# Retention: projection products and value products in two runs instead of interleaved

## What was changed

In each step, the products of the heads with v are no longer handed to `project` as filling; the projections are issued first, and then all of the products with the state and with v.

```diff
-                    small = numerators(s - 1) if s >= 1 else []
-                    for product in small[:-H]:
+                    project(min(s + 1, T - 1), "qk" if s < T - 1 else "vg")
+                    if 0 < s < T - 2:
+                        project(s + 1, "vg")
+                    for product in numerators(s - 1) if s >= 1 else []:
                         product()
-                    own = small[-H:]
-
-                    project(min(s + 1, T - 1), "qk" if s < T - 1 else "vg", own[:H // 2])
-                    if 0 < s < T - 2:
-                        project(s + 1, "vg", own[H // 2:])
-                    else:
-                        for product in own[H // 2:]:
-                            product()
                     for b in range(NB):
                         scores(s, b)
```

## What the kernel has to compute

```python
q = h @ q_w
k = h @ k_w * scaling
v = h @ v_w
g = h @ g_w
...
qk = jnp.einsum('bhsd,bhtd->bhst', qr, kr) * mask
denom = jnp.clip(jnp.abs(jax.lax.stop_gradient(jnp.sum(qk, axis=-1, keepdims=True))), 1.0, None)
qk = qk / denom
o = jnp.einsum('bhst,bhtd->bhsd', qk, v_h)
...
o = jax.nn.silu(g) * o
o = o @ out_w
```

## The kernel as it stood

| | us |
|---|---|
| median of 3 runs | 514.78 |
| range of the runs | 512.73 to 521.44 |
| profiled execution, first to last instruction (span) | 510.6 |
| TensorE matmuls busy | 476.8 (93%) |
| TensorE weight loads busy | 399.4 (78%) |
| VectorE busy | 276.2 (54%) |
| ScalarE busy | 217.9 (43%) |
| GpSimd busy | 171.9 (34%) |

### One profiled run, no edit

How to read it: one execution, slowest core, us unless ns; L and a number is a source line. 1 busy time by engine, 2 the same in 40 slices (tenths; PEclk the granted TensorE clock), 3 DMA queues, 4 the chain that set the end, 5 groups by cost and what they waited for, 6 DMA issues and landing times.

```text
span 510.6 us, 8500 instructions
## 1 busy us (share of the span) xinstructions
PE 476.8 (93%) x2698; PEld 399.4 (78%) x2698; DVE 276.2 (54%) x525; ACT 217.9 (43%) x410; POOL 171.9 (34%) x171
## 2 busy tenths in 40 slices
PE   3979999999999879999999779978999999999996
PEld 1768888888888757777876668966888888888885
DVE  4574555555555765455565433267555555555545
ACT  3754344334433244444453345536543344334431
POOL 3262222222222333555555449532222222222220
PEclk9998999999999989999999989999999999999999
DMA  8214343334347000000000001211153433243302
GB/s 252 73 46 143 98 134 97 111 90 134 100 120 230 25 12 0 2 1 1 1 1 1 22 12 51 70 34 41 47 164 87 132 117 99 84 132 120 95 22 82
DMA packets 43095, 39.34 MB, mean 77 GB/s; under 512 B 3824, under 2 KB 33792, under 8 KB 43072
## 3 DMA queue, kind: packets, MB, share of 16 engines
q1 hardware_dynamic: 42944, 38.90, 25.1%
q10 hardware_dynamic: 128, 0.13, 0.1%
HBM read 37.84 MB, written 1.18 MB: 76 GB/s over the span
## 4 chain that ended last, share of the span: by engine, by line
PE 80%; DVE 9%; POOL 4%; ACT 3%; issue 2%; SPq 1%; DMA 1%; DVEq 0%; ACTq 0%; POOLq 0%
PE ps L345 23%; PE ps L347 23%; PE ps L349 23%; PE ps L592 4%; PE ps L555 4%; POOL f L1240 2%; DVE y L870 1%; DVE stats L860 1%; DVE hT_lo L936 1%; DVE hid L932 1%; DMA raw_gu<-in_sWu 1%; DVE x L950 1%; ACT hT_hi L721 1%; DVE att L1030 1%; PE ps L583 1%
## 5 line engine op out<-in xcount | busy, mean ns | idle before, releaser
L936 DVE TENSOR_TENSOR hT_lo<-hid,hT_hi 128x512 fp32r<-128x512 f32 x88 | 78.6, 893 | 104.6 <-ACT hT_hi L721 104.6
L345 PE MATMUL ps<-yT_hi,gu_hi 128*128 128x512 f32 x320 | 129.0, 403 | 2.2 <-DVE yT_lo L884 1.5
L349 PE MATMUL ps<-yT_lo,gu_hi 128*128 128x512 f32 x320 | 127.6, 399 | 0.0
L347 PE MATMUL ps<-yT_hi,gu_lo 128*128 128x512 f32 x320 | 127.5, 399 | 0.0
L345 PE MATMUL ps<-d_hi,hT_hi 128*128 128x256 f32 x352 | 100.8, 286 | 3.9 <-DVE hT_lo L936 3.9
L347 PE MATMUL ps<-d_hi,hT_lo 128*128 128x256 f32 x352 | 100.1, 284 | 0.0
L349 PE MATMUL ps<-d_lo,hT_hi 128*128 128x256 f32 x352 | 100.0, 284 | 0.0
L1180 POOL TENSOR_TENSOR d_lo<-raw_d,d_hi 128x256 fp32r<-128x256 f32 x44 | 33.7, 766 | 143.0 <-ACT d_hi L690 142.9
L1173 POOL TENSOR_TENSOR gu_lo<-raw_gu,gu_hi 128x512 fp32r<-128x512 f32 x36 | 46.6, 1297 | 92.6 <-ACT gu_hi L684 92.6
L345 PEld LDWEIGHTS ps<-d_hi,hT_hi 128*128 128x128 f32 x352 | 67.6, 192 | 8.3 <-DVE hT_lo L936 5.0
L345 PEld LDWEIGHTS ps<-yT_hi,gu_hi 128*128 128x128 f32 x320 | 61.2, 191 | 14.2 <-issue 2.0
(11 more groups left out here) (125 smaller groups left out, 521.3 us busy)
## 6 DMA issues: line engine op xcount, KB each, us to landing
bc<-comb_T SPq DMA_DIRECT2D x64, 256.0 KB, 3.5
raw_gu<-in_Wg SPq DMA_DIRECT2D x32, 128.0 KB, 3.0
raw_gu<-in_Wu SPq DMA_DIRECT2D x32, 128.0 KB, 2.9
raw_d<-in_Wd SPq DMA_DIRECT2D x32, 128.0 KB, 2.0
x<-in_x SPq DMA_DIRECT2D x4, 256.0 KB, 3.8
cos_t<-in_cos_t SPq DMA_DIRECT2D x1, 1024.0 KB, 6.8
sin_t<-in_sin_t SPq DMA_DIRECT2D x1, 1024.0 KB, 8.9
raw_gu<-in_fc_w SPq DMA_DIRECT2D x8, 128.0 KB, 2.1
```

What stands on the lines that cost most here:

```text
L345: nc.tensor.matmul(dst, w_hi, m_hi, start=start, stop=False, skip_group_check=True)
L347: nc.tensor.matmul(dst, w_lo, m_hi, start=False, stop=False, skip_group_check=True)
L349: last = nc.tensor.matmul(dst, w_hi, m_lo, start=False, stop=stop, skip_group_check=True)
L936: nc.vector.tensor_tensor(hT_lo[:, j, h], hid[:, j], hT_hi[:, j, h].bitcast(F32), ALU.subtract).then_inc(hlo_done, 1)
```

## Expected

The prediction took TensorE to bound the retention loop, with hardly an idle moment. Its terms, -0.5 us and +1 us for an added wait, were summed as no change: 515.5 us, range 511.5 to 523.5.

## Measured

The edit cost 1.6% of the run time.

The changed kernel took 523.6 us (median of 4, 519.13 to 526.21) against 514.7 us before: a ratio of 1.0157, 95% interval 1.0096 to 1.0219. It is slower; whether by less than 2% the interval leaves open. The median lies 0.1 us above 523.5, the upper end of the range that was forecast.

A forecast was written before the change was run, and what follows sets the result against it.

The forecast's parts named there:

- both streams run at their own rate inside the mixture: Retention loop, TensorE: projection and value products take 6.23 us apart against 6.25 mixed; under 1 us over seven steps.
- The -0.5 us in its sum: Retention loop: the sum's term of -0.5 us, beside +1 us for the added wait, giving no change.
- the new wait of the v, g projection for z: Next token tile's projection waits for an earlier tile's z from VectorE: some 0.4 us in two or three steps, about 1 us.
- nothing else moves: Last value product ends where it did, and the chain behind it (squares, root, scaling) starts from there; no cost.
- the one on the clock: Score products after each of six thin value runs start at half clock, losing 1 to 2 us each: 526 us; few steps expected.

## Afterwards

### Why the prediction was right on the order of the products and wrong on the clock

The forecast was no change, 515.5 us with a range of 511.5 to 523.5; the kernel took 523.6 us against 514.7 us before, 1.57% more by the ratio of the runs (0.96 to 2.19%). So the time lies at the very end of the range, 0.1 us above it. That the ratio came out under 2% is luck: the prediction put 0.86 on that because it expected hardly any loss of clock, and a loss of clock came in most steps.

The main cause of the slowdown is TensorE's clock. With the heads' products with v (the value products) in one run of 32 records of 17 columns, the granted clock fell to 0.50 near the end of that run in six of the seven steps of the retention loop that have one. The score products behind it ran at half rate: in one step four of them took 3.46 us where the next four took 1.71. This is an estimated 10.3 of the 10.9 us that these six steps grew by in the profiled execution. It is shown by three things. In a second profiled execution of the changed kernel the clock happened to stay up in the second and fifth steps, and they took 11.88 and 11.64 us, as the 11.95 and 11.60 us of the kernel before. And with the value products still apart from the projections but in two runs of 16 records, five steps kept a clock of 1.00 and the time was that of the kernel before, 517.19 us against 516.38, where the changed kernel took 523.94. Over whole executions on that chip the mean granted clock was 0.967 with the change and 0.982 without it (medians of 4 and 13); of 516 us that is an estimated 7.7 us, and the times lie 7.6 us apart.

Point by point:

- The prediction said that both streams run at their own rate inside the mixture, so that laying them apart changes a block by less than 0.1 us. That held: the two steps without a fall just named differ from before by 0.07 us or less. The -0.5 us in its sum has no working: 6.25 less 6.23 us is 0.02 us a step, 0.14 us in seven. This changes nothing in the outcome.
- It put the new wait of the v, g projection for z, which VectorE adds up, at 0.4 us in two or three steps, 1 us in all. In the first profile the wait came in two steps, 0.19 and 0.35 us: right in kind, half the size.
- It said that nothing else moves, as the chain behind the value products starts where it did. The busy times of VectorE, ScalarE and GpSimd stayed within 0.3 us.
- The step that failed is the one on the clock. The prediction named the fall, at half clock for some 2 us in each of six runs, priced it at 1 to 2 us a step and 526 us in all, and then expected it "in few steps at most", for which it gave no reason. It came in six steps of seven, 3.41 us at half clock each, and cost about 1.7 us each. The only fall that the prediction quoted, at 188 us, stood behind transposes and gaps. Here no gap was needed: in a stretch of the value run of the third step TensorE's records cover 3.22 of 3.22 us, and the clock fell 0.1 us behind the run.

In these traces the granted clock is 0.50 or 1.00 in every stretch that does not straddle a change. The Trainium skill, "TensorE: Matmul & The Clock Gate", section "What's actually happening", names these two states, 1.2 and 2.4 GHz; the traces agree. In the third step of the changed kernel TensorE's records cover 13.55 of 13.55 us, and the clock fell there all the same. The Trainium skill's same page, section "HAM oscillation — how this bites in real kernels", tells of such falls behind waits for data, in which TensorE stands still, and takes idle gaps as the thing to avoid. By that rule alone no fall was due in this step; the measurement decides.

About 1.8 us of the 12.4 us between the two profiled spans lie outside the seven steps. Ahead of the loop it is 0.7 us, which varies with the execution: the loop begins at 188.10 us in the first profile of the changed kernel, and at 187.44 us in its second as in the kernel before. Behind the loop it is 1.1 us, and there too the clock was lower: 0.70 from 300.00 to 317.00 us, against 0.90 in the stretch of the kernel before that answers to it, 288.73 to 305.73. Why the clock was at half rate for longer there is not shown. It stays open why one execution loses the clock in a given step and another does not: with the same instructions the second and fifth steps fell in one execution and not in another, and the kernel before, whose profile has no fall in these steps, had executions of 521.75 and 522.31 us at a mean granted clock of 0.967. It stays open, too, how much dense work suffices: nine added products of 240 columns, spread through the value run, went with a clock of 1.00 in four steps and a fall in three.

### What to carry to other kernels

A stretch in which TensorE issues without a gap can still cost it its clock: here 32 records of 17 columns in a row did so in six steps of seven in one profiled execution. Most of the bill comes in the dense products behind it, not in the thin ones. Before pulling interleaved products apart, look for how long the thin ones will then stand alone, and compare that with the thin runs that the trace already holds at a clock of 1.00; the kernel before had none above 18 records. If the order has to change, two short thin runs with a dense block between them kept the clock in all five steps here that had them, where one run of twice the length lost it in most, and the kernel's time was that of the kernel before.

### What the runs showed of the hardware

The falls recur with the loop. In the first profile of the changed kernel the steps 2 to 5 took 13.58, 13.55, 14.03 and 13.73 us, and each had a fall of 3.41 us near the end of its value run. In a second execution of the same kernel two steps had no fall and two had one of double length, 14.56 and 15.71 us for the steps 1 and 4. In the seven steps both were at half clock for 20.5 us, and both came to nearly the same span, 523.0 and 522.0 us.

The 17-column products are themselves no slower apart: 3.49 us for 32 records in a step where the clock fell only behind them, 0.109 each, against 0.107 in the shorter run of 18 of the kernel before.
